# Reciprocal roots in fewer steps, shorter moments, and layer norms applied tile by tile

**Trace summary.** The page is one execution under the profiler, slowest core; times in us unless marked ns, Lnnn a source line. Parts: engine busy times, 40 slices in busy tenths (PEclk is TensorE's granted clock), DMA queues, the critical chain, the costliest instruction groups (busy, mean ns, idle before and its releaser), DMA issues.

```text
span 440.8 us, 8998 instructions
## 1 busy us (share of the span) xinstructions
PE 356.3 (81%) x3356; PEld 204.3 (46%) x3356; DVE 375.1 (85%) x1287; ACT 212.7 (48%) x396; POOL 118.7 (27%) x126
## 2 busy tenths in 40 slices
PE   7879988869987477999999988903699597089994
PEld 3347443435775333666666655601344231046663
DVE  3987788899997688799999997788866978788997
ACT  2483455224103224888887764400355343039993
POOL 4000020100000000888888770000000017404442
PEclk9998999989999688999999999965799885589998
DMA  8900000000000000000000000000000001000000
GB/s 325 405 8 1 0 3 0 4 1 1 0 0 1 1 0 1 1 3 4 1 1 3 2 2 1 2 0 0 1 1 0 2 3 26 20 1 1 14 15 24
DMA packets 2938, 9.73 MB, mean 22 GB/s; under 512 B 592, under 2 KB 1232, under 8 KB 2768
## 3 DMA queue, kind: packets, MB, share of 16 engines
q1 hardware_dynamic: 1376, 5.23, 3.1%
q10 hardware_dynamic: 1008, 3.42, 1.9%
q0 software_dynamic: 512, 0.53, 0.5%
HBM read 8.63 MB, written 0.52 MB: 21 GB/s over the span
## 4 chain that ended last, share of the span: by engine, by line
PE 30%; DVE 22%; issue 4%; ACT 2%; POOL 1%; DMA 1%; DVEq 0%; ACTq 0%
PE bank L1481 8%; PE bank L1482 7%; PE bank L1512 6%; DVE both L964 6%; PE bank L1418 2%; DVE hx L1348 2%; DVE rs L1326 2%; PE bank L1878 2%; PE bank L1876 2%; DVE rs L1346 2%; POOL kvx_mem L389 1%; PE bank L1538 1%; DVE bst L677 1%; DVE xn L700 1%; DVE xn L702 1%
## 5 line engine op out<-in xcount | busy, mean ns | idle before, releaser
L361 POOL TENSOR_TENSOR kvx_mem<-kvx_mem 128x512 f16<-128x512 f32 x64 | 74.2, 1163 | 100.1 <-ACT kvx_mem L496 100.1
L1418 PE MATMUL bank<-xs 128*128 128x512 f16 x185 | 52.1, 442 | 37.1 <-DVE bst L677 35.7
L1512 PE MATMUL bank<-w_high,kvx_mem 128*128 128x64 f16 x768 | 60.0, 193 | 4.5 <-POOL kvx_mem L361 1.8
L1512 PEld LDWEIGHTS bank<-w_high,kvx_mem 128*128 128x128 f16 x768 | 52.6, 98 | 16.6 <-POOL kvx_mem L371 3.4
L1512 PE MATMUL bank<-w_low,kvx_mem 128*128 128x64 f16 x768 | 59.8, 193 | 0.0
L1481 PE MATMUL bank<-xs,w_high 128*128 128x512 f16 x128 | 50.1, 391 | 3.3 <-DVE kvx_mem L1018 2.7
L1512 PEld LDWEIGHTS bank<-w_low,kvx_mem 128*128 128x128 f16 x768 | 49.2, 98 | 7.3
L1418 PEld LDWEIGHTS bank<-xs 128*128 128x128 f16 x185 | 19.9, 111 | 66.1 <-DVE bst L677 37.4
L1482 PE MATMUL bank<-xs,w_low 128*128 128x512 f16 x128 | 50.0, 391 | 0.0
L1018 DVE SCALAR_TENSOR_TENSOR kvx_mem<-kvx_mem,bank 128x512 f32<-128x512 f32 x64 | 43.6, 683 | 4.9 <-ACT kvx_mem L491 3.9
L491 ACT ACTIVATE kvx_mem<-bank 128x512 f32<-128x512 f32 x64 | 38.1, 596 | 19.0 <-PE bank L1482 18.9
(11 more groups left out here) (359 smaller groups left out, 746.8 us busy)
## 6 DMA issues: line engine op xcount, KB each, us to landing
kvx_mem<-in_m SPq DMA_DIRECT2D x1, 2560.0 KB, 13.7
pack_l<-in_l ACTq DMA_DIRECT2D x1, 898.5 KB, 18.7
kvx_mem<-in_m SPq DMA_DIRECT2D x1, 768.0 KB, 18.6
pack_c<-in_c ACTq DMA_DIRECT2D x1, 648.0 KB, 5.8
pack_l<-in_l SPq DMA_DIRECT2D x1, 586.5 KB, 15.5
pack_x<-in_x SPq DMA_DIRECT2D x1, 512.0 KB, 5.5
pack_half<-in_half ACTq DMA_DIRECT2D x1, 512.0 KB, 7.8
pack_c<-in_c ACTq DMA_DIRECT2D x1, 512.0 KB, 14.1
```

What stands on the lines that cost most here:

```text
L361: nc.gpsimd.tensor_tensor(gl[:, n % DEPTH, :], gw[:, n % DEPTH, :], gh[:, n % DEPTH, :], ALU.subtract).then_inc(S["unit_low_pool"], 1)
L1418: T.matmul(bank[unused][:, :], xs[:, 0:P], xs[:, 0:512], start=True, stop=True)
L1512: mm = T.matmul(out_bank[:, at + 64 * t:at + 64 * t + 64], part[:, n % DEPTH, P * t:P * t + P], w[f"w2_{m}"][:, 64 * un:64 * un + 64], sta ...
```

**Starting point.**

| what | value |
|---|---|
| median time of 3 runs | 441.72 us (441.42 to 442.32) |
| span of the profiled execution, first to last instruction | 440.8 us |
| mean granted TensorE clock | 0.907 |
| VectorE busy | 375.1 us (85%) |
| TensorE products busy | 356.3 us (81%) |
| ScalarE busy | 212.7 us (48%) |
| GpSimd busy | 118.7 us (27%) |
| chain that ended last, by engine | PE 30%, DVE 22%, issue 4% |

**Computes.**

```python
x = x + _L0_conv_ref(_ln_c(x), ...)      # linear attention
t = t + _L0_ffn_ref(_ln_t(t), ...)       # 8 experts, top 2
x = x + _L1_conv_ref(_ln_c(x), ...)      # dilated attention, with a norm over 16 channels inside
t = t + _L1_ffn_ref(_ln_t(t), ...)       # 16 gated experts, top 2
x = x + _L2_conv_ref(_ln_c(x), ...)      # pooled coefficients, 20 Sinkhorn steps, 3x3 convolution
t = t + _L2_ffn_ref(_ln_t(t), ...)       # 8 experts, top 2
x = x + _L3_conv_ref(_ln_c(x), ...)      # nearest of 256 codes
t = t + _L3_ffn_ref(_ln_t(t), ...)       # 8 experts, top 2

def _ln_t(v, eps=1e-05):                 # _ln_c: the same over channels, eps=1e-06
    m = jnp.mean(v, axis=-1, keepdims=True)
    s = jnp.var(v, axis=-1, keepdims=True)
    return (v - m) / jnp.sqrt(s + eps)
```

**Change tried.** All reciprocal roots take a seed in one operation, of `tensor_scalar` on the bit pattern, and one factored polynomial of degree four in place of two steps. The layer norms' moments keep sums instead of means and fold the scale into the root. The normalisation is one `tensor_scalar` per tile (subtract the mean, multiply by the root, both per-partition scalars) in place of two broadcast passes. VectorE no longer waits for its own normalised chunks before the low halves; those wait for the high halves as before. The early norms have five steps fewer, three fewer where they stop at the root.

```diff
+
+ROOT_SEED, ROOT_SCALE = 1597465600, 0.7232105252122479
+ROOT_A, ROOT_B = -3.0691175775657884, 2.75621803370482
+ROOT_D, ROOT_E = -0.6536787696847534, 0.8934365469223141
...
+            def issue(ins, behind):
+
+                steps[0] += 1
+                ins.then_inc(S["vec_step"], 1)
+                dve.wait_ge(S["vec_step"], steps[0] - behind)
+
+            def root_from(y, src, scale, tmp, part):
+
+                seq(V.scalar_tensor_tensor(tmp, y, scale, y, ALU.mult, ALU.mult))
+                seq(V.tensor_tensor(tmp, tmp, src, ALU.mult))
+                steps[0] += 1
+                V.scalar_tensor_tensor(part, tmp, ROOT_A, tmp, ALU.add, ALU.mult).then_inc(S["vec_step"], 1)
+                issue(V.scalar_tensor_tensor(tmp, tmp, ROOT_D, tmp, ALU.add, ALU.mult), 1)
+                seq(V.scalar_tensor_tensor(part, part, ROOT_B, y, ALU.add, ALU.mult))
+                seq(V.scalar_tensor_tensor(y, tmp, ROOT_E, part, ALU.add, ALU.mult))
+
             def rsqrt(dst, src, n, bits=None, part=None):
 
                 if bits is None:
                     bits, part = seed[:, 0:n], step_part[:, 0:n]
-                seq(V.tensor_scalar(bits, src.bitcast(i32), 1, None, ALU.arith_shift_right))
-                seq(V.tensor_scalar(dst.bitcast(i32), bits, -1.0, float(0x5F1FFFF9), ALU.mult, ALU.add))
-
-                tmp = bits.bitcast(fp32)
-                seq(V.scalar_tensor_tensor(tmp, dst, -0.703952253, dst, ALU.mult, ALU.mult))
-                seq(V.tensor_tensor(tmp, tmp, src, ALU.mult))
-                seq(V.scalar_tensor_tensor(dst, tmp, 1.68191391, dst, ALU.add, ALU.mult))
-
-                V.scalar_tensor_tensor(tmp, dst, -1.0, dst, ALU.mult, ALU.mult)
-                seq(V.tensor_scalar_mul(part, dst, 3.0 / 8))
-                seq(V.tensor_tensor(tmp, tmp, src, ALU.mult))
-                seq(V.scalar_tensor_tensor(tmp, tmp, 10.0 / 3, tmp, ALU.add, ALU.mult))
-                seq(V.scalar_tensor_tensor(dst, tmp, 5.0, part, ALU.add, ALU.mult))
+                seq(V.tensor_scalar(dst.bitcast(i32), src.bitcast(i32), -0.5, float(ROOT_SEED), ALU.mult, ALU.add))
+                root_from(dst, src, ROOT_SCALE, bits.bitcast(fp32), part)
 
...
-            def stats(src, x0, x1, eps, signal=False):
-
-                tile_stats(src, x0, x1, signal)
-                moments(x0, x1, eps)
-
-            def moments(x0, x1, eps):
+            def norm_factor(x0, x1, eps):
 
                 st, t = bst[:, x0:x1, :], slice(x0, x1)
-                V.tensor_tensor(mean[:, t], st[:, :, 1], st[:, :, 4], ALU.add)
-                V.tensor_tensor(gap[:, t], st[:, :, 1], st[:, :, 4], ALU.subtract)
-                seq(V.tensor_tensor(veps[:, t], st[:, :, 2], st[:, :, 5], ALU.add))
-                V.tensor_scalar_mul(mean[:, t], mean[:, t], 0.5)
-                V.scalar_tensor_tensor(gap[:, t], gap[:, t], 0.25, gap[:, t], ALU.mult, ALU.mult)
-                seq(V.tensor_scalar(veps[:, t], veps[:, t], 1.0 / C, eps, ALU.mult, ALU.add))
-                seq(V.tensor_tensor(veps[:, t], veps[:, t], gap[:, t], ALU.add))
-
-            def normed(src, x0, x1):
-
-                seq(V.tensor_tensor(xn[:, x0:x1, :], src[:, x0:x1, :], bc(mean[:, x0:x1], C), ALU.subtract))
-                for x in range(x0, x1, 4):
-                    V.tensor_tensor(xn[:, x:x + 4, :], xn[:, x:x + 4, :], bc(rstd[:, x:x + 4], C), ALU.mult)\
-                        .then_inc(S["src_ready"], 1)
+                y, q, tmp, part = rstd[:, t], veps[:, t], seed[:, t].bitcast(fp32), step_part[:, t]
+                steps[0] += 1
+                V.tensor_tensor(gap[:, t], st[:, :, 1], st[:, :, 4], ALU.subtract).then_inc(S["vec_step"], 1)
+                issue(V.tensor_tensor(q, st[:, :, 2], st[:, :, 5], ALU.add), 1)
+                steps[0] += 1
+                V.scalar_tensor_tensor(gap[:, t], gap[:, t], C / 4, gap[:, t], ALU.mult, ALU.mult)\
+                    .then_inc(S["vec_step"], 1)
+                issue(V.tensor_tensor(mean[:, t], st[:, :, 1], st[:, :, 4], ALU.add), 1)
+                seq(V.scalar_tensor_tensor(q, q, C * eps, gap[:, t], ALU.add, ALU.add))
+                steps[0] += 1
+                V.tensor_scalar(y.bitcast(i32), q.bitcast(i32), -0.5, float(ROOT_SEED + (3 << 23)), ALU.mult, ALU.add)\
+                    .then_inc(S["vec_step"], 1)
+                issue(V.tensor_scalar_mul(mean[:, t], mean[:, t], 0.5), 1)
+                root_from(y, q, ROOT_SCALE / C, tmp, part)
+
+            def normed_tiles(src, x0, x1):
+
+                for x in range(x0, x1):
+                    last = V.tensor_scalar(xn[:, x, :], src[:, x, :], mean[:, x:x + 1], rstd[:, x:x + 1],
+                                           ALU.subtract, ALU.mult)
+                    if x % 4 == 3:
+                        last.then_inc(S["src_ready"], 1)
 
...
                 elif step == 9:
                     V.tensor_scalar_mul(mean[:, t], mean[:, t], 0.5)
-                    V.scalar_tensor_tensor(gap[:, t], gap[:, t], 0.25, gap[:, t], ALU.mult, ALU.mult)
-                    last = V.tensor_scalar(b, b, 1.0 / C, EPS_C, ALU.mult, ALU.add)
+                    last = V.scalar_tensor_tensor(gap[:, t], gap[:, t], C / 4, gap[:, t], ALU.mult, ALU.mult)
                 elif step == 10:
-                    last = V.tensor_tensor(b, b, gap[:, t], ALU.add)
+                    last = V.scalar_tensor_tensor(b, b, C * EPS_C, gap[:, t], ALU.add, ALU.add)
                 elif step == 11:
-                    last = V.tensor_scalar(seed[:, t], b.bitcast(i32), 1, None, ALU.arith_shift_right)
+                    last = V.tensor_scalar(y.bitcast(i32), b.bitcast(i32), -0.5, float(ROOT_SEED + (3 << 23)),
+                                           ALU.mult, ALU.add)
                 elif step == 12:
-                    last = V.tensor_scalar(y.bitcast(i32), seed[:, t], -1.0, float(0x5F1FFFF9), ALU.mult, ALU.add)
+                    last = V.scalar_tensor_tensor(tmp, y, ROOT_SCALE / C, y, ALU.mult, ALU.mult)
                 elif step == 13:
-                    last = V.scalar_tensor_tensor(tmp, y, -0.703952253, y, ALU.mult, ALU.mult)
+                    last = V.tensor_tensor(tmp, tmp, b, ALU.mult)
                 elif step == 14:
-                    last = V.tensor_tensor(tmp, tmp, b, ALU.mult)
+                    V.scalar_tensor_tensor(part, tmp, ROOT_A, tmp, ALU.add, ALU.mult)
+                    last = V.scalar_tensor_tensor(tmp, tmp, ROOT_D, tmp, ALU.add, ALU.mult)
                 elif step == 15:
-                    last = V.scalar_tensor_tensor(y, tmp, 1.68191391, y, ALU.add, ALU.mult)
+                    last = V.scalar_tensor_tensor(part, part, ROOT_B, y, ALU.add, ALU.mult)
                 elif step == 16:
-                    V.scalar_tensor_tensor(tmp, y, -1.0, y, ALU.mult, ALU.mult)
-                    last = V.tensor_scalar_mul(part, y, 3.0 / 8)
-                elif step == 17:
-                    last = V.tensor_tensor(tmp, tmp, b, ALU.mult)
-                elif step == 18:
-                    last = V.scalar_tensor_tensor(tmp, tmp, 10.0 / 3, tmp, ALU.add, ALU.mult)
-                elif step == 19:
-                    last = V.scalar_tensor_tensor(y, tmp, 5.0, part, ALU.add, ALU.mult)
-                elif step < 22:
-                    x = slice(4 * (step - 20), 4 * (step - 20) + 4)
-                    last = V.tensor_tensor(xn[:, x, :], res[:, x, :], bc(mean[:, x], C), ALU.subtract)
+                    last = V.scalar_tensor_tensor(y, tmp, ROOT_E, part, ALU.add, ALU.mult)
                 else:
-                    x = slice(4 * (step - 22), 4 * (step - 22) + 4)
-                    V.tensor_tensor(xn[:, x, :], xn[:, x, :], bc(rstd[:, x], C), ALU.mult).then_inc(S["src_ready"], 1)
+                    normed_tiles(res, 4 * (step - 17), 4 * (step - 17) + 4)
                     return
...
             def ln(s, src, eps):
                 x0 = 8 if f"ln{s}" in AFTER_MOE else 0
-                stats(src, x0, NT, eps, signal=True)
-                rsqrt(rstd[:, x0:NT], veps[:, x0:NT], NT - x0)
-                normed(src, x0, NT)
-                dve.wait_ge(S["src_ready"], chunks * SPL.index(f"ln{s}") + chunks)
+                tile_stats(src, x0, NT, signal=True)
+                norm_factor(x0, NT, eps)
+                normed_tiles(src, x0, NT)
...
-                for step in range(17, 20 if m == 0 else 24):
-                    early_norm(step)
+                if m == 2:
+                    early_norm(17)
+                    early_norm(18)
...
-                    if LAG + 2 * U + 2 <= k < LAG + 2 * U + 22:
+                    if LAG + 2 * U + 2 <= k < LAG + 2 * U + 17:
                         if k == LAG + 2 * U + 2:
                             dve.wait_ge(S["out_added"], added_before(m) + 2 * U)
                         early_norm(k - LAG - 2 * U + 2)
-                    if k == LAG + 2 * U + 25:
+                    if k == LAG + 2 * U + 20:
```

(15 more changed lines are left out.)

**Estimate beforehand.** Around every layer norm a single VectorE chain was taken to bound the kernel, its dependent rounds setting the time, with TensorE limiting some gains. The gains summed to 11 us, minus about 1 for stalls: 431.5 us, between 428.0 and 435.5.

**Effect.** Change in run time: -0.46%.

| kernel | median us | against the kernel before, 95% interval |
|---|---|---|
| before | 442.08 (20 runs, 440.49 to 442.94) | 1 |
| changed | 439.86 (20 runs, 437.54 to 441.32) | 0.9954 (0.994 to 0.9968) |

The change gains 2.2 us, half a per cent. 431.5 us was forecast, with 435.5 as the upper end of the range. The profiled execution is the fastest of the twenty (437.54 us, span 435.7), so its profile shows a larger lead, 5.1 us, than the median run has.

What follows compares the result with a forecast made beforehand.

Steps and rivals of the forecast that it cites:

- the half norm after this stage: Half norm after the second expert stage: forecast to gain 1.3 us.
- Sixteen tile operations at 0.16 us: Normalisation on VectorE: sixteen operations replace two passes at an estimated 0.16 us each, 2.6 us together, no gain in itself.
- the full norms before the second, third and last experts: Full norms before these expert stages: 1.2 us gained each before the second and third, 0.6 before the last.
- the earlier first chunk for ScalarE: Tile-by-tile normalisation: ScalarE gets its first chunk a microsecond sooner; half norms may save 0.2 to 0.3 us.
- Moments and roots: Norm chain on VectorE: twelve dependent rounds become nine, at about 0.21 us each, leaving 1.9 us of 2.97.
- Three wide roots: Three wide reciprocal roots: 0.8 us gained at each, 2.5 us together.
- The norm ahead of the first expert stage: Norm before the first expert stage, limited by TensorE: 0.1 us gained.
- stalls that were not named: Whole kernel: about 1 us taken off the summed gain of 11 us for stalls.
- The first norm: First layer norm of the kernel: 1.1 us gained.
- The root on pooled values: The pooled reciprocal root: 0.65 us gained.
- the last norm: Norm before the last experts: TensorE's fixed number of filler products leaves 0.36 us idle, so 0.6 us gained.
- The slow rival: Tile operations do not overlap, cost 0.45 us each: 4.5 us more per full norm, 2.3 per half; about 447; slower 0.03.

**Why the prediction was wrong.**

**The main cause.** The change shortens the roots by about as much as forecast, and gives back three quarters of the gain in two ways: VectorE now waits for ScalarE in the second expert stage, and the tile operations of the norms take longer than the passes that they replace. With roots and moments alone, and normalisation and low halves as before, the kernel takes 432.31 us, 9.9 us less than the kernel before in the same series of runs (442.24). As changed it takes 439.86 us. Of the 7.6 us between them, 3.4 us are a new wait in the second expert stage (439.86 to 436.51 us with VectorE's two early low halves moved back behind ScalarE's high halves), 0.4 us, which is within the noise, went with the stage's tile operations (to 436.13), and 3.8 us went with the tile operations of the other norms (to 432.31).

**The wait in the second expert stage: a term that the sum lacked.** The prediction gave the half norm after this stage 1.3 us and nothing to the stage itself. But the diff also moved two low halves from units 62 and 64 of VectorE's loop (a unit is one pass of it) to 57 and 59, while ScalarE makes the high halves that they need at units 59 and 61 of its own. VectorE idled 0.94 and 0.86 us for them, the step from one weighted unit to the next rose to 3.25 us twice, where a steady step takes 1.33 us and one with a late low half 1.93, and the lead over the kernel before fell from 5.8 us at the stage's start to 1.2 us at its end in the profile. That the order is the cause, not the place or the tile operations, two runs show. With ScalarE's high halves four units earlier and VectorE untouched the wait was gone and the kernel took 435.1 us. With the tile operations of this stage replaced by passes, and the low halves left early, VectorE still idled 0.93 and 0.86 us and the kernel took 439.4 us. Nobody had to measure anything to see this: the new loop indices in the diff had to be compared with those of the engine that was not in it.

**Sixteen tile operations at 0.16 us: mis-sized.** The row that this rested on, an operation over 128x64 of 0.249 us, has one per-partition scalar; the new operation has two. Sixteen took 3.65 us, not 2.6, against 2.65 us for the two passes. A run with other scalars, which leaves parts of three norms out, shows the price: 1.72 us with two constants, 2.69 with one per-partition scalar, 3.66 with two. The estimate was close for one scalar (0.17 us), and the forecast that tile by tile is "no gain in itself" became a loss of about a microsecond at the full norms before the second, third and last experts; the earlier first chunk for ScalarE did not make up for it. From the statistics to the logits these three norms gained 0.23, 0.29 and 0.22 us in the changed kernel, and 1.26, 1.24 and 1.19 us in the profile with roots and moments alone; for the first two 1.2 us each was forecast. The Trainium skill's page "VectorE: DVE Perf Modes", section "The TRN2 errata — SBUF-src ops pay a fixed extra latency per instruction", says that many small tiles each pay a fixed latency; by its 58 cycles plus half a cycle per element at 0.96 GHz an operation is estimated at 0.094 us. The trace agrees without per-partition scalars (1.72 us for sixteen, about 0.10 each from start to start) and shows more than twice as much with two of them.

**Moments and roots: right.** The prediction counted dependent rounds, twelve to nine, and said 1.9 us in place of 2.97: measured 1.90. Three wide roots were to give 2.5 us: they gave 0.9, 0.85 and 0.83. The norm ahead of the first expert stage, held by TensorE's own work, was to give 0.1 us: 0.2. That roots and moments alone gain 9.9 us where 10 us was forecast for the whole is in part luck, since single terms missed by more than half a microsecond and about 1 us had been taken off for stalls that were not named.

**Where smaller parts went.** The first norm gave 0.53 us, not 1.1, since VectorE then waits 0.53 us for TensorE's first projection. The root on pooled values became 0.64 us shorter on VectorE, as forecast, but the wait for ScalarE behind it grew by the same amount, from 0.97 to 1.61 us. At the last norm the prediction let TensorE's filler cap the gain at 0.6 us, as if its length were fixed. With roots and moments alone 1.2 us were gained there: the transposes did follow the filler directly, but 5.6 us after its start, where the kernel before took 6.5 us. The slow rival's 447 us, had each tile operation cost 0.45 us, does not follow from its prices: four full norms at 4.5 us and two half norms at 2.3 us more than 431.5 us would make about 454 us.

**What to carry to other kernels.**

Where a diff moves a step to another iteration of one engine's loop, find the iteration in which each engine that feeds it produces its input, in that engine's own order: data that are ready early do not help when their next user stands later in its queue. Price an instruction from a row with the same operands, scalars included; sixteen small operations in place of two wide passes pay for their scalars sixteen times, here 0.97 us for each of the two. When a change bundles a good part with an unproven one, time the parts alone: here the part left alone gains 9.9 us and the bundle 2.2.

**What the hardware showed that was not expected.**

A per-partition scalar costs VectorE about 0.06 us in each of these operations: sixteen over 128x64 take 1.72, 2.69 and 3.66 us with none, one and two.

One of the early tile operations took 1.185 us instead of 0.30: it started at 238.3 us, and GpSimd's subtraction over 128x512 ran from 238.32 to 239.48. The Trainium skill's page "SBUF — State Buffer", section "Who interferes with whom", says that a VectorE operation in a two-port mode and GpSimd block each other for a whole instruction; the trace agrees in this operation, which ended with GpSimd's, though it does not show the mode.
